# Edge groups taken in waves of a pair, with the dense stage inside the edge loop

**Profiler page.** One profiled execution on the slowest core, in us unless ns is written; L12 is line 12 of the kernel. 1 busy time (PEld: TensorE's weight loads), 2 busy tenths in 40 slices (PEclk: granted clock), 3 DMA queues, 4 the chain that ended last, 5 costly groups with the idle time before them and its releaser, 6 DMA issues. The chain is left out here.

```text
span 2210.6 us, 58649 instructions
## 1 busy us (share of the span) xinstructions
PE 1931.4 (87%) x19773; PEld 1217.4 (55%) x19773; DVE 1529.5 (69%) x2769; ACT 663.2 (30%) x1659; POOL 1558.1 (70%) x1682
## 2 busy tenths in 40 slices
PE   5998888898888889988888898888889888888895
PEld 4555555565555555555555555555555555555583
DVE  4776767676677666767766676666667767676677
ACT  3222222222222222222222222222222222222378
POOL 4777777777777777777777777777777777777302
PEclk8899999999999999999999999999999999999895
DMA  9333333433333334333333433333343333333103
GB/s 352 112 112 111 111 112 111 141 112 112 110 112 110 112 111 141 112 112 110 112 110 112 141 112 111 112 110 112 110 140 112 112 111 112 110 112 110 46 1 116
DMA packets 99245, 256.35 MB, mean 116 GB/s; under 512 B 31202, under 2 KB 37692, under 8 KB 98588
## 3 DMA queue, kind: packets, MB, share of 16 engines
q0 software_dynamic: 78304, 211.78, 33.3%
q1 hardware_dynamic: 19340, 34.48, 4.8%
q10 hardware_dynamic: 1584, 9.86, 1.1%
HBM read 243.05 MB, written 12.95 MB: 116 GB/s over the span
## 5 line engine op out<-in xcount | busy, mean ns | idle before, releaser
L482 POOL DMA_INDIRECT xg<-up_table,idx x1612 | 1527.6, 948 | 517.8 <-issue 487.7
L637 PE MATMUL sum_ps<-prod,shot 128*32 128x128 f32 (+1 forms) x12896 | 530.1, 305 | 221.2 <-DVE prod L546 217.8
L540 DVE TENSOR_TENSOR prod<-radial_ps,xg 128x512 f32<-128x512 f32 x403 | 278.0, 690 | 474.7 <-DMA xg<-up_table,idx 468.8
L637 PEld LDWEIGHTS sum_ps<-prod,shot 128*32 128x32 f32 x12896 | 419.6, 110 | 264.5 <-DVE prod L546 260.5
L604 PE MATMUL mlp_ps<-hid,wts 128*128 128x512 f32 x808 | 461.9, 654 | 2.9 <-ACT hid L436 2.9
L618 PE MATMUL radial_ps<-m,r 64*128 64x256 f32 x3224 | 463.7, 407 | 0.0
L618 PEld LDWEIGHTS radial_ps<-m,r 64*128 64x128 f32 x3224 | 280.8, 188 | 328.4 <-issue 309.6
L444 ACT ACTIVATE quarters<-sum_ps 128x256 f32<-128x256 f32 x403 | 154.8, 384 | 910.0 <-PE sum_ps L637 905.2
L543 DVE TENSOR_TENSOR prod<-radial_ps,xg 128x768 f32<-128x768 f32 x403 | 381.6, 947 | 0.0
L546 DVE TENSOR_TENSOR prod<-radial_ps,xg 128x768 f32<-128x768 f32 x403 | 381.5, 947 | 0.0
L436 ACT ACTIVATE hid<-mlp_ps 128x512 f32<-128x512 f32 x404 | 241.6, 598 | 428.4 <-PE mlp_ps L604 300.9
(11 more groups left out here) (108 smaller groups left out, 573.0 us busy)
## 6 DMA issues: line engine op xcount, KB each, us to landing
xg<-up_table,idx POOLq DMA_INDIRECT x1612
rbf_t<-in_rbf SPq DMA_DIRECT2D x200, 64.0 KB
xin<-in_x_pairs SPq DMA_DIRECT2D x10, 640.0 KB, 9.0
up_table<-up_out ACTq DMA_DIRECT2D x10, 640.0 KB, 7.9
x_all<-in_x_sets SPq DMA_DIRECT2D x4, 1600.0 KB, 7.1
out<-res SPq DMA_DIRECT2D x48, 128.0 KB, 1.7
sh_all<-in_sh ACTq DMA_DIRECT2D x1, 3232.0 KB, 13.0
dst_i<-in_dst SPq DMA_DIRECT2D x1, 808.0 KB, 6.3
```

Source lines behind the costliest of these rows:

```text
L482: nc.gpsimd.indirect_dma_start(out=xg[:, b, t, :], out_offset=None, in_=up_table[:, :], in_offset=bass.IndirectOffsetOnAxis(ap=idx[:, b, t ...
L540: nc.vector.tensor_tensor(o[:, :, 0:5:4, :], rad[:, :, 0:2 * C].rearrange("p t (s c) -> p t s c", c=C), rows[:, :, 0:C].unsqueeze(2).broad ...
L637: last = nc.tensor.matmul(o, shot[:, b, tile, harmonic, :], terms, start=(tile, harmonic, quarter) in STARTS, stop=(tile, harmonic, quarte ...
```

**Timings so far.**

- median time: 2210.21 us
- profiled execution: time, span: 2212.36 us, 2210.6 us
- busy share PE, DVE, ACT, POOL: 87%, 69%, 30%, 70%
- gathers (POOL L482): 1,612, 1527.6 us busy, mean 948 ns
- idle of POOL before them: 517.8 us, of which 487.7 "issue"
- products (DVE L540) waiting for a gather: 468.8 us
- sums (PE L637) waiting for products: 217.8 us
- granted TensorE clock, mean: 0.969

**Reference program.**

```python
up0, up1 = h0 @ W_up0, einsum('ncx,cd->ndx', h1, W_up1)
r = silu(silu(silu(edge_rbf @ M1) @ M2) @ M3)          # [E, 64]
tpw = (r @ M4).reshape(-1, 4, C)
x0, x1 = up0[snd], up1[snd]                            # the gather
m0e = tpw[:, 0] * x0 * sh0 + tpw[:, 3] * (x1 . sh1) / sqrt(3)
m1e = tpw[:, 1] * x0 * sh1 + tpw[:, 2] * x1 * sh0
msg0, msg1 = segment_sum(m0e, rcv), segment_sum(m1e, rcv)
A0, A1 = msg0 @ W_lin0, msg1 @ W_lin1                  # from here: the dense stage
vv = sum(A1 * A1)
B0 = Wc0[0]*A0 + Wc0[1]*A0**2 + Wc0[2]*vv + Wc0[3]*A0**3 + Wc0[4]*A0*vv
B1 = (Wc1[0] + Wc1[1]*A0 + Wc1[2]*A0**2 + Wc1[3]*vv) * A1
o0, o1 = B0 @ WB0 + h0 @ Wsc0, B1 @ WB1 + h1 @ Wsc1
n0 = (o0 - mean(o0)) * rsqrt(var(o0) + eps) * gamma0 + beta0     # over all nodes
n1 = o1 * rsqrt(mean(sum(o1*o1)/3) + eps) * gamma1               # over all nodes
out = layernorm(x + concat(n0, n1))                    # the finish, a row at a time
```

**Modification.** The loop runs in waves, one for each pair of groups: four waves (8 groups) an iteration, 50 iterations. In wave w TensorE does one layer each of pairs w+1, w+2 and w+3, the radial weights of pair w, the sums of pair w-1 and the folds of pair w-2. Sums and folds have a PSUM place for each group of a pair. Row numbers and harmonics are loaded in the loop, 4 groups at a time, instead of in one piece ahead of it. GpSimd waits for the products of the pair two before and for row numbers. The dense stage is done in 49 chunks of 128 nodes; 47 of them go into iterations of the loop, three iterations behind the groups that complete them, one into the waves behind it, the last after these. `prepare` works out whether a group could reach back to a node that is already read, and a second pass is run in that case. The parts of `x` for the finish are loaded in five pieces, two of them ahead of the loop. In the finish TensorE adds scaled `o` and `x` of two vector components by two products each, GpSimd adds the other two planes, and a ring of 8 PSUM banks replaces one of 5; `dense_phase` and `node_phase` are gone.

```diff
@@ prepare, SP
-            sp.dma_start(src_all[:, :], src).then_inc(src_loaded, 16)
-            for g in range(2):
-                sp.dma_start(rbf_first[:, g, :], rbf[g]).then_inc(src_loaded, 16)
-            sp.wait_ge(src_loaded, 48)
+            for q in range(2):
+                sp.dma_start(rbf_first[:, q, :], rbf[q]).then_inc(first_loaded, 16)
+            sp.dma_start(idx_first[:, :, :], src[:, 0:2 * HALF_TILES]...).then_inc(first_loaded, 16)
+            sp.dma_start(sh_first[:, :, :, :], sh[:, 0:2 * HALF_TILES, :]...).then_inc(first_loaded, 16)
+            sp.wait_ge(first_loaded, 64)
+            for b in range(OUTRING):
+                sp.wait_ge(stored[b], 16 * -(-(UPCHUNKS - b) // OUTRING))
+            for n in range(EARLY_PARTS):
+                sp.dma_start(x_parts[n][:, :, :], x_sets[:, :, n * RING * P:(n + 1) * RING * P]).then_inc(x_part_loaded[n], 16)
@@ edge_phase, GpSimd
-                    pool.wait_ge(prod_ready, i * U + b - U + 1)
-                    pool.wait_ge(idx_staged, i * U + b + 1)
-                    pool.sem_inc(gather_gate, 1)
-                    gather(b)
+                def gather(i, q):
+                    p = i * WAVES + q
+                    h, place = divmod(q, WAVES // 2)
+                    if not first(p, 2):
+                        pool.wait_ge(prod_ready, p * 2 - 2)
+                    if not first(i):
+                        pool.wait_ge(idx_loaded[h], i * 16)
...
+                    for r in range(2):
+                        if exists(p, r):
+                            ring = (2 * q + r) % U
+                            for t in range(G):
+                                column = (place * 2 + r) * G + t
+                                nc.gpsimd.indirect_dma_start(
+                                    out=xg[:, ring, t, :], out_offset=None, in_=up_table[:, :],
+                                    in_offset=bass.IndirectOffsetOnAxis(ap=indices[:, h, column:column + 1], axis=0))\
+                                  .then_inc(gathered[ring], 16)
@@ edge_phase, SP: row numbers and harmonics of four groups
+                def load_edges(i, h, tiles=HALF_TILES):
+                    if not first(i, 2):
+                        sp.wait_ge(prod_ready, i * UN + h * (UN // 2) - UN // 2)
+                    cols = bass.ds(i * (UN * G) + h * HALF_TILES, tiles)
+                    sp.dma_start(idx_t[:, h, 0:tiles], src[:, cols]).then_inc(idx_loaded[h], 16)
+                    sp.dma_start(sh_t[:, h, 0:tiles, :], sh[:, cols, :]).then_inc(sh_loaded[h], 16)
@@ edge_phase, TensorE
+                def wave(i, q):
+                    w = i * WAVES + q
+                    n = layers_before(w)
+                    if to_come(w, 1):
+                        layer(n, 2, w + 1, (q + 1) % 2, None)
+                    for r in range(2):
+                        if not first(w, 2) and exists(w - 2, r):
+                            folding((w - 2) * 2 + r, r)
+                    if to_come(w, 2):
+                        layer(n + 1, 1, w + 2, q % 2, None)
+                    if not first(i, LAG):
+                        if q == 2:
+                            linear(i - LAG)
+                        if q == 3:
+                            outputs(i - LAG)
+                    for r in range(2):
+                        if not first(w) and exists(w - 1, r):
+                            segment_sum(w * 2 - 2 + r, (2 * q - 2 + r) % UN)
+                        if r == 0 and to_come(w, 3):
+                            layer(n + 2, 0, w + 3, (q + 1) % 2, i * (WAVES // 2) + (q + 3) // 2)
+                        if exists(w, r):
+                            radial(w, q, r)
@@ edge_phase, VectorE
+                def wave(i, q):
+                    w = i * WAVES + q
+                    for r in range(2):
+                        if not first(w) and exists(w - 1, r):
+                            products(*((i, 2 * q - 2 + r) if q else (i - 1, UN - 2 + r)))
+                    for r in range(2):
+                        if not first(w, 2) and exists(w - 2, r):
+                            add((w - 2) * 2 + r, r)
+                    for r in range(2):
+                        if exists(w, r):
+                            onehots(w * 2 + r)
+                            harmonics(i, 2 * q + r)
+                    if not first(i, LAG):
+                        if q == 2:
+                            poly_start(i - LAG)
+                            poly_middle(i - LAG)
+                            poly_end(i - LAG)
+                        if q == 3:
+                            measure_o0(i - LAG)
@@ edge_phase, ScalarE, in a wave
+                        for r in range(2):
+                            if exists(w - 2, r):
+                                move((w - 2) * 2 + r, r)
...
+                        hidden(n, 2, w + 1, (q + 1) % 2)
...
+                        hidden(n + 1, 1, w + 2, q % 2)
...
+                        if q == 1:
+                            copy_sums(i - LAG, i * UN)
+                        if q == 2:
+                            copy_a(i - LAG)
+                            polynomials(i - LAG)
+                        if q == 3:
+                            copy_o(i - LAG)
+                            measure_o1(i - LAG)
...
+                        hidden(n + 2, 0, w + 3, (q + 1) % 2)
@@ end of a pass
-        for s in [*per_pass]:
+        nc.gpsimd.dma_reset(range(gathered[0].num, gathered[-1].num + 1))
+        for s in [*gathered, *per_pass]:
             nc.gpsimd.sem_clear(s)
@@ finish, TensorE
-                for k in range(COMP):
+                for k in range(POOL_COMPS, COMP):
+                    nc.tensor.matmul(vector[:, k - 1], o_of(g, k), diag[:, :], start=True, stop=False)
+                    nc.tensor.matmul(vector[:, k - 1], x_of(g, k), ident[:, :], start=False, stop=True)
+                pe.wait_ge(y_made, g + 1)
+                for k in range(POOL_COMPS):
                     last = nc.tensor.transpose(vector[:, k - 1] if k else y_ps[:, b, :, 0:C], y[:, b, k, :],
                                                ident[:, :])
```

More of the change, by code:

```diff
@@ L348, in _, with to_come, exists, layers_before @@
                                          ALU.arith_shift_right))
-            step(nc.vector.tensor_scalar(passes[:, :], high_i[:, 1:2], 1.0, None, ALU.add))
-def edge_phase(nc, ctx, rbf, rbf_first, x_sets, x_all, up_table, m1d, m4, wts, fold, acc, src_all, rel, sh_all, start_row,
-               passes, columns, sh_loaded, sem):
+            step(nc.vector.tensor_copy(late[:, 1:2], high_i[:, 1:2]))
+            step(nc.vector.tensor_scalar(late[:, 2:3], late[:, 0:1], 0.0, None, ALU.is_gt))
+            step(nc.vector.tensor_tensor(late[:, 2:3], late[:, 2:3], late[:, 1:2], ALU.max))
+            step(nc.vector.tensor_scalar(late[:, 2:3], late[:, 2:3], 1.0, 1.0, ALU.min, ALU.add))
+            step(nc.vector.tensor_tensor(passes[:, :], late[:, 2:3], late[:, 1:2], ALU.add))
+FIRST_LAYERS = ((0, 0), (1, 0), (2, 0), (0, 1), (1, 1), (0, 2))
+assert len(FIRST_LAYERS) == AHEAD
+def to_come(w, count):
+    return not isinstance(w, int) or w + count < PAIRS
+def exists(pair, r):
+    return not isinstance(pair, int) or 0 <= pair * 2 + r < USED
+def layers_before(w):
+    return min(w * 3 + AHEAD, PAIRS * 3 - 1) if isinstance(w, int) else w * 3 + AHEAD
+def last_group(g):
+    return isinstance(g, int) and g == USED - 1
+def run(engine, wave):
+    for i in range(LAG):
+        for q in range(WAVES):
+            wave(i, q)
+    with engine.Fori(LAG, ITERATIONS - 1) as i:
+        for q in range(WAVES):
+            wave(i, q)
+    for w in range((ITERATIONS - 1) * WAVES, PAIRS + 2):
+        wave(*divmod(w, WAVES))
+def edge_phase(nc, ctx, src, sh, rbf, x_sets, idx_first, sh_first, rbf_first, up_table, m1d, m4, wts, fold, wc0, wc1, acc,
+               rel, start_row, passes, columns, o_all, o0_stats, o1_squares, sem):
     def sb(name, shape, dt=f32):
         return ctx.enter_context(nc.sbuf_tensor(name, shape, dt))
-    idx = sb("idx", [P, U, G], u32)
+    idx_t = sb("idx_t", [P, 2, HALF_TILES], u32)
+    sh_t = sb("sh_t", [P, 2, HALF_TILES, COMP])
     rbf_t = sb("rbf_t", [2 * R, 2, PAIRCOLS])
@@ L401, in _ @@
             def _(sp):
-                def load(i, q):
-                    if not first(i, 2):
[L405 to L414, removed]
@@ L415, in _, with load_rbf @@
-                for k in range(COMP):
[L416 to L420, removed]
+                def load_rbf(p, ring):
+                    if not first(p, 4):
+                        sp.wait_ge(mlp_product, p * 3 - 6)
+                    sp.dma_start(rbf_t[:, ring, :], rbf[bass.ds(p, 1), :, :].rearrange("a r c -> r (a c)"))\
+                      .then_inc(rbf_loaded[ring], 16)
@@ new lines, in iteration @@
+                def iteration(i):
+                    for q in range(WAVES):
+                        p = i * WAVES + q + 5
```

(224 more changed lines are left out.)

635 lines of the change are left out of this document (269 added, 366 removed).

**Forecast.** It took GpSimd's gather issue to bound the edge loop. Last gather at 2067.6 us, less 2 at the start, plus 76 for the end, gave about 2142 us, range 2118 to 2176.

**Outcome.** The kernel now needs 2.5% less time.

The changed kernel takes 2155.06 us (median of 8 runs, 2153.16 to 2156.02) against 2210.2 us: a ratio of 0.9749, 95% interval 0.9739 to 0.976.

| stretch, us | before | after | difference |
|---|---|---|---|
| start to the first gather | 47.99 | 47.53 | -0.5 |
| first gather to the end of the last | 2018.7 | 2029.8 | +11.1 |
| end of the last gather to the end of the dense stage | 88.0 | 22.1 | -65.9 |
| from there to the finish: statistics over all nodes (after: the clearing of the pass too, which before lies in the row above) | 10.6 | 8.1 | -2.5 |
| finish, to the end of the span | 45.3 | 50.0 | +4.7 |

The account below looks back on a forecast made before the run.

Parts of the forecast that it names:

- The main cause: Dense stage behind the loop: moved into it except the last chunk, leaving 76 us after the last gather instead of 143.
- 1.01 us in all: Loop: TensorE's wait for a product, once per pair of about 10 us, would just hold dense pieces estimated at 0.45 us.
- GpSimd's wait for whole pairs: Loop: with two pairs of rows in the ring, the older pair's products end some 5 us before GpSimd needs their rows.
- the loop's own price: Edge loop: same 1,612 gathers, 403 groups at 5.02 us, about 2,022 us, should stay unchanged.
- The start: Before the first gather: perhaps 2 us gained, since fewer loads precede it.
- The last gather before the change: End of the old loop: last gather issued at about 2067.6 us, with 143 us following without gathers.
- The end behind the last gather: Everything after the last gather: estimated at 76 us instead of 143.
- the last chunk's output: Behind the last gather: landing, products, sums and last add 8 us, then the last chunk 9.
- The finish with its stores: End of the kernel: finish 43 us (VectorE 25 tiles 38, filling 5), plus last store 2.
- the clock rose: Finish: TensorE's six products per tile take 2.6 us at the low clock's 431 ns, so the clock has to rise.
- the last store: Very end, after the finish: put at 2 us.
- the statistics and the clearing: Between last chunk and finish: clearing and barriers 6 us, statistics with their barriers 8.

**Why the prediction was right, and where it missed.**

The forecast was 2142 us (range 2118 to 2176), the time 2155.06 us, 13 us more.

**The main cause, as forecast: a stage of 77 us went under a loop that has time for it.** Before the change GpSimd's gathers set the loop's pace, 0.95 us and a gap of 0.30 us each, and the dense stage ran alone behind them, from 2078.0 to 2154.7 us. After it, 22.1 us instead of 88.0 lie between the last gather and the end of that stage. In the loop the stage is free: with its chunks left out, GpSimd did 1,280 gathers in 1,600 us, and with them 1,279. It is free because of that bound and not because it is small. With three gathers a group instead of four, TensorE became the bound (busy 1,589 of 1,600 us), the kernel took 1963.3 us, and leaving the dense stage out gave 75 us more. TensorE's part of the stage is 0.32 us a pair (52 us over 160 pairs; estimated: 0.45), and 0.9 us of room were left in a pair of 10.01 us with the stage in it; the forecast had 1.01 us in all, read from one wait of TensorE for products, so there was more room than it knew.

**GpSimd's wait for whole pairs is harmless in the steady loop, as forecast.** I put the products some 5 us ahead of GpSimd's need. In the trace the products of a pair ended at 1004.9 us, and the gather that needs their place began at 1010.85 us. Making GpSimd wait for the later sums instead cost 3.6 us, and its stop at the start grew from 11.84 to 16.16 us. At the start the wait for a pair is not free: the products of the first group of pair 0 ended at 76.1 us and those of the second at 78.4, so by the trace some 2.3 us of the stop are the wait for the second; no run tested that.

**The step that missed: "the change issues the same 1,612 gathers, so the loop's own price should stay".** The pace stayed, the price did not: the stretch of the gathers grew from 2018.7 to 2029.8 us. The waves do layers of pairs three ahead, so nine layers stand before the first product instead of four. Each was a product of 2.05 us at the lower of the two clocks (1.2 GHz; 0.59 granted from 40 to 60 us and 0.52 from 60 to 75, after TensorE had been idle for 7.31 us; 1.12 us at the higher) and a gap of about 0.78 us for ScalarE, and the first product moved from 59.78 to 73.67 us: 13.9 us for five more layers of 2.8. The two pairs of rows in the ring were gathered by 67.4 us, and GpSimd then stood for 11.84 us. I priced the loop by its steady state and never filled the pipeline on paper. Two runs settle it: with the first radial weights made ahead the stop only moved to the next pair (11.31 us, 2156.09 us in all); with the first nine layers narrowed from 512 to 64 columns it vanished, at 2143.49 us. The rival, that the loads of `x` ahead of the loop hold up rows and the first loads, falls with that as the cause of the stop, for these loads were the same in both (with the narrow layers TensorE waited 2.32 us for a load, and GpSimd did not stop). That 2143.49 us is the forecast within 1.5 us is luck in part: in that run the last gather ended at 2063.3 us, 2.3 before the 2065.6 of the forecast (2067.6 less 2), and the end behind it took 78.6 us instead of 76.

**The start gained 0.5 us and not 2** (47.53 us to the first gather, 47.99 before). The last gather before the change, put at 2067.6 us, was issued at 2065.8 and ended at 2066.7 us.

**The end behind the last gather was 80.2 us, not 76.** Two terms were too small. From the last gather to the last chunk's output it took 22.1 us instead of 17: one chunk before the last also runs behind the gathers, and its products stood ahead of the last sum; without it the whole end was 5.3 us shorter. The finish with its stores took 50.0 us instead of 45. Its engines did get faster, as forecast: the clock rose to 1.00 with TensorE busy for 9.63 of the first 10 us, and ScalarE was done 37.4 us after the finish began, where 43 had been put and 40.9 were needed before. The term that was too small is the last store, put at 2 us: 12.5 us lay between ScalarE's last tile and the end of the span. The 49 stores, 0.67 us apart on average, were issued until 5.6 us after ScalarE, and 6.9 us more (4.0 before the change) passed until the last had landed and the kernel ended. Against this, the statistics and the clearing took 8.1 us instead of 14. That the stores limit the end of the finish is read from the trace; no run tested it.

The Trainium skill, page "Perfetto Trace Analysis", section "DMA Instruction — SWDGE (GPSIMD)", says that the row of a GpSimd DMA ends when its descriptors are written, not when the data has moved. The trace agrees: the last gather's row ended at 2077.31 us, and its product, released by the DMA, began at 2079.68 us. So the 0.95 us are GpSimd's own work, and a DMA share of 0.42 in the loop says nothing against a gather bound.

**What to carry to other kernels.**

A stage that runs alone behind a loop can go into the loop for nothing if the engine that sets the pace has no part in it and the next engine has room (here 0.32 us of TensorE a pair, with 0.9 us left); check this by the gaps of that engine, and by shortening its work once to see which engine comes next and how far off it is. A deeper pipeline is paid for when it fills: count what stands before the first result, at what it costs there (here 2.8 us a layer, of which 2.05 us is the product that takes 1.12 us in the steady loop), and compare it with what the rings ahead can hold. Here, moving one early step forward only moved the stop, since the work in front stayed the same.

**What the runs showed of the hardware that I had not expected.**

The stores of the finish changed from 128 partitions of 1 KB to 64 partitions of 2 KB. Before, 189 GB/s went with a DMA share of 0.57 (2200 to 2205 us); after, 206 GB/s took 0.89. To issue one took SyncE 0.33 us before and 0.60 us after (medians), so 49 of them became a row that ended behind ScalarE. The stores before and after (ns, least, median and most; first and last start), and a stretch of the changed kernel in which only stores ran:

```profile
L1092 SPq DMA_DIRECT2D out<-res x49: 332/332/436, 2172.1 to 2206.2; - x49
L1165 SPq DMA_DIRECT2D out<-res x49: 467/597/1687, 2117.7 to 2150.1; - x49
```

```profile
2145.00:2150.00 5.00, 0.00 (x0) 0.00 (x0) 0.00 (x0) 0.00 (x0) 0.00 (x0) 0.50 0.89 206
```

The Trainium skill, page "DMA: Bandwidth & Descriptors", section "Rules for kernel authors", advises one transfer of 128 partitions instead of two of halves; no run here shows what that would give.

The last store has only 53 partitions, of 2 KB each. While it alone was left, the share was 0.06, that of one DMA engine in 16, and 20 GB/s moved:

```profile
2152.00:2157.00 5.00, 0.00 (x0) 0.00 (x0) 0.00 (x0) 0.00 (x0) 0.00 (x0) 0.50 0.06 20
```

It was issued at 2150.1 us and SyncE waited for it until 2157.1, while the full stores of 128 KB landed 2.4 us after their issue (median). That its number of partitions is the reason was not tested.
